# Session weights by a 0/1 product on TensorE, and the kernel tables, masks and lag products dealt out anew

**Profile.** The page is one execution under the profiler, slowest core; times in us unless marked ns, Lnnn a source line. Parts: engine busy times, 40 slices in busy tenths (PEclk is TensorE's granted clock), DMA queues, the critical chain, the costliest instruction groups (busy, mean ns, idle before and its releaser), DMA issues.

```text
span 203.3 us, 4157 instructions
## 1 busy us (share of the span) xinstructions
PE 165.8 (82%) x1633; PEld 86.4 (43%) x1644; DVE 129.5 (64%) x346; ACT 80.4 (40%) x117; POOL 72.2 (35%) x96
## 2 busy tenths in 40 slices
PE   0785977199999399988999999699999968989820
PEld 0221362144564143653544745399975642121100
DVE  4782788981669978799446473344474648888610
ACT  0379760025424035450353301400015517999900
POOL 5777700560431000620002600600677762473330
PEclk9997599759999999999999999999999999999995
DMA  3699998000005600055029999995699999278370
GB/s 63 194 289 303 361 370 212 2 2 3 0 9 200 208 2 3 0 206 210 6 33 308 349 347 349 357 342 209 203 235 400 410 407 393 75 218 354 117 285 14
DMA packets 31891, 40.90 MB, mean 201 GB/s; under 512 B 6368, under 2 KB 23808, under 8 KB 31872
## 3 DMA queue, kind: packets, MB, share of 16 engines
q1 hardware_dynamic: 27320, 27.49, 41.8%
q0 software_dynamic: 4096, 13.11, 17.8%
q10 hardware_dynamic: 456, 0.04, 0.2%
HBM read 27.96 MB, written 12.66 MB: 200 GB/s over the span
## 4 chain that ended last, share of the span: by engine, by line
PE 62%; DVE 16%; ACT 9%; issue 5%; ACTq 2%; DMA 1%; POOL 0%; DVEq 0%
PE duo L1114 17%; PE duo L1226 12%; PE duo L1247 6%; ACT hid L664 5%; PE duo L1123 5%; PE duo L1076 4%; PE duo L1067 3%; PE duo L1055 3%; PE duo L1165 3%; PE duo L1258 3%; ACT hid L575 2%; DVE tmask L754 2%; DVE c_t L761 1%; DMA bs_sb<-in_b_sess 1%; PE duo L1091 1%
## 5 line engine op out<-in xcount | busy, mean ns | idle before, releaser
L1114 PE MATMUL duo<-c_hi,wb 128*128 128x512 f16 x128 | 42.8, 390 | 0.5
L664 ACT ACTIVATE hid<-duo 128x1024 f32<-128x1024 f32 x32 | 31.0, 1021 | 30.1 <-PE duo L1247 29.1
L513 POOL TENSOR_TENSOR u_lo<-u,u_hi 128x512 bf16<-128x512 f32 x15 | 17.3, 1168 | 69.0 <-ACT u_hi L601 69.0
L575 ACT ACTIVATE hid<-duo,bias_h 128x512 f32<-128x512 f32 x32 | 19.6, 693 | 13.3 <-PE duo L1055 13.3
L1114 PE MATMUL duo<-c_lo,wb 128*128 128x512 bf16 x54 | 21.2, 393 | 0.0
L1114 PEld LDWEIGHTS duo<-c_hi,wb 128*128 128x128 f16 (+1 forms) x128 | 12.9, 101 | 16.6 <-issue 4.2
L601 ACT CAST u_hi<-u 128x512 f16<-128x512 f32 x16 | 9.9, 618 | 23.8 <-DVE u L880 23.6
L1076 PE MATMUL duo<-ident,c_t 128*128 128x128 f32 x64 | 10.7, 314 | 10.3 <-DVE c_t L761 10.3
L880 DVE SCALAR_TENSOR_TENSOR u<-duo,bb_col,u 128x512 f32<-128x512 f32 x16 | 11.5, 746 | 10.6 <-PE duo L1123 10.5
L467 POOL DMA_INDIRECT w_raw<-in_w_sess,row_w x16 | 15.8, 989 | 6.1 <-issue 4.6
L1258 PE MATMUL duo<-hid,down_sb 128*32 128x512 f32 x128 | 17.0, 605 | 1.0 <-ACT hid L664 1.0
(11 more groups left out here) (192 smaller groups left out, 306.9 us busy)
## 6 DMA issues: line engine op xcount, KB each, us to landing
x_sb<-in_x SPq DMA_DIRECT2D x16, 256.0 KB, 5.0
u<-in_x_steps SPq DMA_DIRECT2D x4, 1024.0 KB, 8.3
x_rows<-u SPq DMA_DIRECT2D x8, 512.0 KB, 5.5
x_sb<-k_rev SPq DMA_DIRECT2D x16, 256.0 KB, 6.5
toep<-k_rev SPq DMA_DIRECT2D x8, 256.0 KB, 4.8
y_rows<-c_hi SPq DMA_DIRECT2D x4, 512.0 KB, 5.7
toep<-in_w_base_t SPq DMA_DIRECT2D x1, 1024.0 KB, 7.5
ph<-k_rev SPq DMA_DIRECT2D x4, 256.0 KB, 5.9
```

The costliest lines, as they stand in the source:

```text
L513: nc.gpsimd.tensor_tensor(u_lo[:, i, :, b], u[:, g % 2, i], u_hi[:, i, :, b], ALU.subtract).then_inc(s_ul, 1)
L575: nc.scalar.activation(hid0[:, (4 * m + r) % 8, :], cond_banks(m)[r][:, :], ACT.Gelu, bias=bias_h[:, 4 * m + r:4 * m + r + 1]).then_inc(s_ ...
L664: nc.scalar.activation(hid1[:, 2 * v % 8:2 * v % 8 + 2, :], ps_u(v)[:, :, :], ACT.Gelu).then_inc(s_ug, 1)
L1114: mm(acc[:, :], w[:, k, P * i:P * (i + 1)], c[:, g % 2, k, :], start=(k == 0 and w is wb_hi and c is c0_hi), stop=False, skip_group_check= ...
```

**Timings so far.**

| | before |
|---|---|
| median of 3 runs | 208.6 us (206.89 to 208.82) |
| the profiled execution: time, span | 205.2 us, 203.3 us |
| TensorE (PE) busy | 165.8 us, 82% of the span |
| VectorE (DVE) busy | 129.5 us, 64% |
| ScalarE (ACT) busy | 80.4 us, 40% |
| GpSimd (POOL) busy | 72.2 us, 35% |
| chain that ended last | PE 62%, DVE 16%, ACT 9%, issue 5% |
| indirect loads of the session weights (POOL) | 16, of 989 ns each |

**Task.**

```python
# x: 16 x 4 = 64 sequences, 32 channels, 512 steps
# layer 0, conditioning: each sequence has a session (0..7) and a channel count
xm = x * cmask[:, :, None]
W = W_sess[session_ids]                       # (64, 32, 64)
h = gelu(einsum('bct,bch->bht', xm, W) + b_sess[session_ids][:, :, None])
c = (einsum('bht,hs->bst', h, W2) + b2[None, :, None]) * tmask[:, None, :]
# layer 0, a linear layer with top-2 routed low-rank additions over the 512 steps
x = x + (c @ W_base.T + b_base + lora(c))
# layer 1, a causal convolution along time; its kernel per channel is a sum of 64 damped turns
A = -exp(log_A_real) + 1j * A_imag;  dtA = A * exp(log_dt)[:, None]
Cs = C * (exp(dtA) - 1) / A
K = 2 * real(einsum('hn,hnl->hl', Cs, exp(dtA[:, :, None] * arange(512))))
y = (causal_conv(x * mask, K) + x * mask * D) * mask
# layer 1, 16 small two-layer heads over a permuted time axis, added to x
x = x + heads(y)
```

**Change tried.** The weights of the first four groups (sixteen batches) are no longer gathered: a table of all session weights (`w_tab`) is multiplied on TensorE by a 0/1 matrix (`pick`) that VectorE builds from sessions, channels and channel counts, and VectorE copies the product to `w_raw`. The gathers of the other twelve groups stay. The exponential of the kernel's rates becomes a Tanh on ScalarE with five short VectorE operations; phases, poles and decays stand in new places; the doublings and squares, masks and weights, and the upper powers move between the passes `g`; `kernel_lags` stands one linear product later in pass 2, with `first`, `second` and `turned` of step 7 later too. An early Gelu on one element stands ahead of the others, some transfers are issued in another order, and TensorE's warming products are split differently.

```diff
+            sp.dma_start(sc_all[:, :, :], ...).then_inc(s_all, 16)
+            for i in range(2):
+                sp.dma_start(x_sb[:, i, :], xg[i]).then_inc(s_x[i], 16)
             sp.dma_start(sc_w[:, :], ...).then_inc(s_idx, 16)
...
-            sp.wait_ge(s_wg[1], 16)
             sp.dma_start(ar_t, ...).then_inc(s_ar, 16)
# GpSimd
-            for i in range(NG):
+            for i in range(2 * NA, NG):
                 session_weights(i)
# ScalarE
+            act.dma_start(w_tab[:, :, :], w_sess.rearrange("(k e) c h -> (e c) k h", k=2)).then_inc(s_tab, 16)
...
-            for n in range(2):
-                act.wait_ge(s_wg[n], 16)
-                nc.scalar.activation(w_raw[:, n, :], w_raw[:, n, :], ACT.Copy, scale=cmask[:, n:n + 1]).then_inc(s_wa, 1)
+            def kernel_turns():
+                act.wait_ge(s_ka, 1)
+                nc.scalar.activation(ex, kre, ACT.Tanh, scale=0.5)
+                nc.scalar.activation(ksin[:, 0, :], ks[:, 5, 0:NST], ACT.Sin)
+                nc.scalar.activation(ksin[:, 1, :], ks[:, 5, 0:NST], ACT.Sin, scale=0.5).then_inc(s_kb, 1)
+            act.wait_ge(s_wz, 1)
+            nc.scalar.activation(tiny[:, :], warm[0:1, 0:1], ACT.Gelu)
...
             for n in range(2, 4):
                 cond_hi(n)
+            kernel_turns()
# VectorE
+            link(V.tensor_scalar(same_chan[:, :], t_row[:, 0:C], chan_of_p[:, 0:1], None, ALU.is_equal))
+            dve.wait_ge(s_all, 16)
+            for k in range(2):
+                link(V.tensor_scalar(hot[:, :, k, :], sc_all[...], float(-BPG * k), quad_of_p[:, 0:1], ALU.add, ALU.is_equal))
+                link(V.scalar_tensor_tensor(hot[:, :, k, :], sc_all[...], chan_of_p[:, 0:1], hot[:, :, k, :], ALU.is_gt, ALU.mult))
+            for i in range(NA):
+                V.tensor_tensor(pick[:, 2 * i:2 * i + 2]..., hot..., same_chan..., ALU.mult).then_inc(s_pick, 1)
...
+            def picked_weights(i):
+                dve.wait_ge(s_pw, i + 1)
+                V.tensor_copy(w_raw[:, 2 * i:2 * i + 2, :], bank[5 + i][:, 2 * HID * i:2 * HID * (i + 1)]...
+                              ).then_inc((s_wa, s_wm)[i], (1, 2)[i])
...
-            def kernel_exp():
-                link(V.tensor_scalar(kz[:, 0:NST], kre, -87.0, None, ALU.max))
-                exp_small(ks[:, 2, 0:NST], ksc[:, 0:NST], kz[:, 0:NST], ks[:, 0, 0:NST], ks[:, 1, 0:NST])
...
+            def kernel_decays():
+                dve.wait_ge(s_kb, 1)
+                link(V.tensor_scalar(exm2, ex, -1.0, 1.0, ALU.mult, ALU.add))
+                link(V.reciprocal(exm2, exm2))
+                link(V.scalar_tensor_tensor(em1, ex, 2.0, exm2, ALU.mult, ALU.mult))
+                link(V.tensor_scalar(ex, em1, 1.0, None, ALU.add))
+                V.tensor_scalar(exm2, ex, -2.0, None, ALU.mult).then_inc(s_ke, 1)
...
             for n in range(4):
                 steps_mask(n)
+            kernel_rates()
             for n in range(4, 6):
                 weights(n)
+            kernel_phases()
...
-            kernel_exp()
+            kernel_poles()
...
                     cond_masked(2 * m + j)
+                if g == 0:
+                    kernel_decays()
+                if g == 2:
+                    kernel_upper()
                 route_second(g)
                 for j in range(2):
                     cond_lo(2 * m + j)
+                route_weights(g)
+                if g == 1:
+                    doubled(1)
+                    square(2)
                 if g == 2:
                     kernel_lo()
-                route_weights(g)
                 turned_lo(g)
                 if g == 1:
-                    doubled(3)
+                    doubled(2)
...
                 if g < NT - 2:
-                    for n in range(2 * m + 4, 2 * m + 8):
+                    for n in range(2 * m + 6, 2 * m + 8):
                         weights(n)
                         steps_mask(n)
+                result(g, 3)
                 if g == 0:
                     dve.wait_ge(s_kf, 1)
                     square(0)
                     doubled(0)
                     square(1)
-                    doubled(1)
-                    square(2)
-                    doubled(2)
+                if g == 1:
+                    doubled(3)
+                    set_rows()
+                if g == 2:
                     dve.wait_ge(s_clen, 16)
                     V.tensor_tensor(lmask[:, :, :], ...)
-                if g == 1:
-                    kernel_upper()
-                    set_rows()
# TensorE
+            def session_products(i):
+                pe.wait_ge(s_pick, i + 1)
+                if i == 0:
+                    pe.wait_ge(s_tab, 16)
+                for n in (2 * i, 2 * i + 1):
+                    for k in range(2):
+                        last = mm(bank[5 + i][:, HID * n:HID * (n + 1)], pick[:, n, k, :], w_tab[:, k, :], start=(k == 0), stop=(k == 1))
+                last.then_inc(s_pw, 1)
...
                 turned(m)
-                if g == 2:
-                    kernel_lags()
                 linear_base(g, 1, range(KC))
+                if g < 2:
...
+                else:
+                    kernel_lags()
+                    low_rank_turned(g)
+                    linear_base(g, 2, range(KC))
+                    first(m + 1)
+                    for i in range(3):
+                        linear_lora(g, i)
+                    linear_base(g, 3, (0,))
+                    second(m + 1)
+                linear_base(g, 3, (1, 2, 3))
```

More of the change, by code:

```diff
@@ L70, in adaln_ffn_kernel @@
     NM = NG // 2
-    WARM = 16
+    WARM = 18
     KLEN = T + P
@@ L105, in adaln_ffn_kernel @@
         w_raw = sb("w_raw", [P, NG, HID])
+        sc_all = sb("sc_all", [P, BPG, 2 * NG], I32)
+        w_tab = sb("w_tab", [P, 2, HID])
+        same_chan = sb("same_chan", [P, C])
+        hot = sb("hot", [P, 2 * NA, 2, BPG])
         sid_e = sb("sid_e", [NS, B], I32)
@@ L178, in adaln_ffn_kernel @@
         squares = tables[:, 2560:2560 + 5 * 2 * C].rearrange("p (k c h) -> p k c h", k=5, c=2)
+        pick = tables[:, 0:2 * NA * 2 * P].rearrange("p (n k q) -> p n k q", n=2 * NA, k=2)
         skip_at = sb("skip_at", [1, NI])
@@ L184, in adaln_ffn_kernel @@
         warm = c0_hi[:, 1, 0, :]
+        tiny = sb("tiny", [1, 1])
         zeros = sb("zeros", [C, 2, P], F16)
@@ L256, in adaln_ffn_kernel @@
         s_wz = sem("s_wz")
+        s_all = sem("s_all")
+        s_tab = sem("s_tab")
+        s_pick = sem("s_pick")
+        s_pw = sem("s_pw")
         s_wa = sem("s_wa")
@@ L368, in _ @@
         def _(sp):
+            sp.dma_start(sc_all[:, :, :], bass.AP(tensor=sess_chan_by4.tensor, offset=0, ap=[[0, P], [2 * NG, BPG], [1, 2 * NG]])
+                         ).then_inc(s_all, 16)
+            xg = x.rearrange("(g b) c t -> g (b c) t", b=BPG)
+            for i in range(2):
+                sp.dma_start(x_sb[:, i, :], xg[i]).then_inc(s_x[i], 16)
             sp.dma_start(sc_w[:, :], bass.AP(tensor=sess_chan_by4.tensor, offset=0, ap=[[2 * NG, BPG], [0, C], [1, 2 * NG]])
                          ).then_inc(s_idx, 16)
+            for i in range(2, GPT):
+                sp.dma_start(x_sb[:, i, :], xg[i]).then_inc(s_x[i], 16)
             sp.dma_start(kai[:, :], bass.AP(tensor=a_im.tensor, offset=0, ap=[[0, 2], [NST, C], [1, NST]])).then_inc(s_kin, 16)
-            xg = x.rearrange("(g b) c t -> g (b c) t", b=BPG)
-            for i in range(GPT):
-                sp.dma_start(x_sb[:, i, :], xg[i]).then_inc(s_x[i], 16)
             sp.dma_start(seq_sb[:, :], seq_len.rearrange("(one b) -> one b", one=1).broadcast_to([P, B])).then_inc(s_seq, 16)
             sp.dma_start(kc[0:C, :, :], c_ri).then_inc(s_kci, 16)
-            sp.wait_ge(s_wg[1], 16)
             sp.dma_start(ar_t, low_router_t.rearrange("(k p) n -> p k n", p=P)).then_inc(s_ar, 16)
@@ L561, in _ @@
         def _(act):
-            act.dma_start(kz[:, 0:NST], bass.AP(tensor=log_a_re.tensor, offset=0, ap=[[0, 2], [NST, C], [1, NST]])).then_inc(s_kin, 16)
-            act.dma_start(kz[:, NST:NST + 1], bass.AP(tensor=log_dt.tensor, offset=0, ap=[[0, 2], [1, C], [1, 1]])).then_inc(s_kin, 16)
+            act.dma_start(w_tab[:, :, :], w_sess.rearrange("(k e) c h -> (e c) k h", k=2)).then_inc(s_tab, 16)
             act.dma_start(sid_e[:, :], sess_row.broadcast_to([NS, B])).then_inc(s_bs, 16)
@@ L568, in _ @@
                 act.dma_start(w2_sb[HID * i:HID * (i + 1), :], w2).then_inc(s_w2, 16)
+            act.dma_start(kz[:, 0:NST], bass.AP(tensor=log_a_re.tensor, offset=0, ap=[[0, 2], [NST, C], [1, NST]])).then_inc(s_kin, 16)
+            act.dma_start(kz[:, NST:NST + 1], bass.AP(tensor=log_dt.tensor, offset=0, ap=[[0, 2], [1, C], [1, 1]])).then_inc(s_kin, 16)
             def gelu(m, r):
@@ L632, in _ @@
                 cond_hi(n)
+            kernel_turns()
             for g in range(NT - 1):
                 m = 2 * g + 2
-                spread(g)
-                for j in range(2):
-                    cond_hi(2 * m + j)
```

(116 more changed lines are left out.)

4 lines of the change are left out of this document (removed).

**Forecast.** VectorE was taken to set the pace where the change acts. The terms 3.3 + 4.1 - 1 + 3 + 1 - 0.8 gave some 9.6 us, and perhaps a little from TensorE's clock: 198.6 us, range 194 to 203.

**Effect.** The edit saved 4.5% of the run time.

The changed kernel takes 194.69 us (median of 4 runs, 194.54 to 194.76); the kernel before, run beside it, 207.75 us (4 runs, 203.19 to 208.82). The kernel before has a slower state that some of its runs fell into, and the ratio, 0.955 (95% interval 0.9498 to 0.9602), is taken from its faster runs alone, so it is not the quotient of the two medians; it puts the kernel before near 203.9 us (194.69 / 0.955, an estimate).

What follows compares the result with a forecast made beforehand.

Steps and rivals of the forecast that it cites:

- a little for the clock: Whole kernel: perhaps a small extra gain, given no size, from TensorE's clock with fewer pauses.
- At the start: Ahead of the first c_t: VectorE's 3.77 us idle and some 2.5 us earlier waits, less new work, gain about 3.3 us.
- from 86 to 96 us: Stretch of the kernel before from 86 to 96 us: a gain of 1 us, under a ceiling of 1.2 us.
- The exponential's place: 25 to 39 us: the second exponential moves from VectorE to a Tanh on idle ScalarE, taking 4.1 us off c_t's path.
- the doublings: 59 to 71 us: doublings and a mask leave; a gain of 3 us, with TensorE's 3.8 us of idle as ceiling.
- the later part: Convolution and heads: moves along with the earlier gains, but loses 0.5 to 1 us, entered as 0.8, through late lag products.
- the term of the waits: Ahead of the first c_t: VectorE's 3.77 us of idle and some 2.5 us of earlier waits counted as gain.
- I expect the first products near 7 us: Kernel start: the 0/1 product needs no gather, so TensorE's first products, before at 12.47 us, would start near 7 us.
- two gathers and a mask: Kernel start, before the change: the first products were said to start at 12.47 us because they stood behind these.
- VectorE stays the limit: Kernel start: after a gain of about 3.3 us at c_t, VectorE would still set the pace.
- the decays: 25 to 39 us: 1.3 us of work now ahead of the second routing step and c_lo may give 1 us back.
- The later lag products: Later part: lag table stored some 3 us later within its stage, transfers behind it may run late; 0.5 to 1 us loss.

**Why the prediction was right in its sum, and wrong in its first term.**

**The total.** The prediction was 198.6 us, with 194 to 203 as its range: 9.6 us and a little for the clock less than the 208.6 us then known. Measured were 194.69 us against 207.75 us (ratio 0.955, interval 0.9498 to 0.9602). The gain was near the forecast: 9.2 us by the ratio, 10.5 us between the two profiled executions. The time itself lies 3.9 us under the forecast mainly because the forecast started from 208.6 us, and the ratio puts the kernel before near 203.9 us.

That the sum came out is luck in part, for its terms erred both ways. At the start 3.3 us was forecast and 0.44 came, and from 86 to 96 us it was 1 and 0.26. The exponential's place brought 4.56 us between the second and the fourth `c_t`, where 3.1 and a little for the clock were forecast; the doublings 3.50 us instead of 3; the later part 0.45 us instead of a loss of 0.8; and 0.74 us came between the first and the second `c_t`, which no term had.

**The main cause** is the work on the convolution's tables taken out of VectorE's list ahead of `c_t`, the tile that TensorE waited for. With the exponential, the doublings and the masks put back, and the 0/1 product kept, the kernel took 204.57 us, the same as the kernel before within 0.4% (ratio 0.9996, interval 0.9956 to 1.0036). With that work where the change put it and the gathers put back instead, it took 197.98 us. In the traces of before and after, TensorE's waits for `c_t` fell from 10.3 to 3.5 us.

**The start: forecast 3.3 us, measured 0.44 us at the first `c_t`**, the first of VectorE's masked copies (there is one pair of them for each of the steps 0 to 7). The forecast took VectorE's idle 3.77 us in front of `c_t` and some 2.5 us of earlier waits as gone, less 3 us of new work. VectorE's new work was smaller: it is busy for 12.40 us ahead of the first `c_t`, where it was 10.43, so 1.97 us. What failed is the term of the waits: its idle time there fell from 8.64 to 6.23 us, by 2.41 us and not 6.3, and 2.41 less 1.97 is the 0.44. New waits took the place of the old: 1.34 us for the session numbers, 0.77 us for the products with them, 1.78 us for the bias product behind those.

"I expect the first products near 7 us" failed as well: they came at 12.22 us, against 12.47 before. A product needs no gather, but it needs a matrix, and the matrix needs session numbers. Those landed at 4.51 us, VectorE needed until 6.99 us for the matrices, TensorE 3.68 us for 16 products, and further products stood behind those in TensorE's order. Nor had the old start been held by "two gathers and a mask": the masked weights were ready at 10.47 us, and TensorE was at its warming products until about 12.5. Earlier products would have brought little. In two traces where this code is the same they started at 10.55 and 10.99 us, and the first `c_t` still came at 18.31 and 18.73 us (18.63 in the kernel after), because VectorE worked at its own list until then (in both, its last wait ahead of that `c_t`, 0.88 and 1.02 us for the sequence lengths, ended before 11 us). That VectorE stays the limit was forecast, and was right.

With gathers put back in the changed kernel, the first convolution came 2.16 us later and the time was 197.98 us; but there two of the weight masks stood late in VectorE's list, so this doesn't show that the product is faster than gathers. With the table work put back and the product kept, at 204.57 us, no worth of the product is seen.

**The exponential: forecast 4.1 us less 1 for the decays; put back, it delays the first convolution by 6.12 us**, of which 2.75 us are the delay less the decays, 2.35 us TensorE's clock, and the other 1.02 us was lost in that trace ahead of the exponential's place. The mechanism was right, and so was the size of the delay: from the pair of `c_lo` that VectorE makes in front of the table work to the `c_t` of step 2 it took 10.90 us before (28.25 to 39.15) and 6.99 after (27.34 to 34.33), 3.91 us less. The clock was all but left out. The prediction counted VectorE's instructions and left "perhaps a little" for the clock. Before, TensorE stood still for 5.64 us waiting for `c_t`, and behind the pause it ran at a granted clock of 0.57 on average for 6.18 us, the low one of its levels (1.2 and 2.4 GHz) for most of it; after the change the pause is 1.74 us and the clock 1.00 (the first two lines are of before, the last is of after):

```profile
39.95 1.97 PE L1076 MATMUL duo<-ident,c_t 128*128 128x128 f32 x8 [5.64 <-DVE c_t L761]
```

```profile
39.95:46.13 6.18, 6.18 (x21) 3.25 (x21) 4.79 (x17) 1.26 (x3) 3.65 (x13) 0.57 0.00 1
```

```profile
35.14 1.31 PE L1132 MATMUL duo<-ident,c_t 128*128 128x128 f32 x8 [1.74 <-DVE c_t L809]
```

With the exponential back and 24 products of zeros in the pause, the clock stayed at 1.00, and from the `c_t` of step 2 to the first convolution it took 2.35 us less than without them. The Trainium skill, in "TensorE: Matmul & The Clock Gate", Part 1, says that the low clock is the resting state and activity lifts it; these traces agree: 0.55 behind a pause of 5.65 us, 1.00 when that pause was filled.

**The decays** did cost what was forecast, about 1 us: behind the step 2 transposes TensorE now waits 0.87 us for `c_lo` and 0.43 us for `hw`, which VectorE makes behind the decays, and from the `c_t` of step 2 to that of step 3 it takes 12.06 us, where it took 10.93 with the decays gone and the clock kept at 1.00 by the products of zeros. The faster clock more than paid for it: before, the same stretch took 12.98 us. The Tanh and two Sines on ScalarE cost the end nothing: they and two table loads were over at 30.92 us, and ScalarE then stood idle for 6.74 us; a third load, for the next Gelu, ended at 40.13 us, 0.89 us before that Gelu's input came from TensorE. In the Trainium skill, "ScalarE activation tables: per-element evaluation and per-set limits", section "What a function is on this engine", a switch of sets costs one load of 1283 ns; the trace has 1.28 us for each.

**The doublings: forecast 3 us, measured 3.50 us.** From the transposes of step 3 to those of step 4 TensorE took 16.51 us before (54.14 to 70.65) and 13.01 after (48.40 to 61.41), 3.50 us less. Two doublings, a square and the lag mask put back alone made the first convolution 3.48 us later, 2.92 us of it behind the place where they were put, and the kernel took 199.27 us. The ceiling that the forecast took from TensorE's idle time in that stretch, 3.8 us, held: `c_t` itself came 4.32 us sooner there, and what lies above the ceiling only had it ready before TensorE took it up.

**The stretch from 86 to 96 us: forecast 1 us, measured 0.26** (TensorE is 9.50 us ahead at the transposes of step 6 and was 9.24 us ahead at those of step 4). **The later lag products: forecast 0.8 us of loss, none measured**: from the transposes of step 6 to the first convolution it took 36.93 us before and 36.48 after, and from there to the end 71.4 and 70.95 us. The store of the lag table did come later within its stage, by 2.14 us (9.23 us behind the step 6 transposes, 7.09 before). But the transfers behind it, which the prediction feared, held up nothing: in both traces TensorE waits 1.50 us in front of the first convolution, and it waits for ScalarE's `u_hi`.

**Do the parts add up?** Put back one at a time they delay the first convolution by 6.12, 3.48 and 2.16 us, 11.8 in all, where the two kernels differ by 9.95. But 1.02 us of the first and 0.56 us of the second were lost in those traces ahead of the work put back. Without them the sum is 10.2 us, near the 9.95. What is left is less than the traces differ from each other, so no overlap of the parts is shown. The smaller moves (phases, poles, upper powers, the lag products, the order of transfers) have no run of their own.

**What to carry to other kernels.**

Before costing an engine that waits, look at what it really waits for: the session products of the kernel before stood behind warming products and not behind their gathers. Where it waits for a tile, list everything that the producing engine does ahead of that tile in program order; work that can stand behind it, or on an engine that idles there, is the gain, at up to its full length. A pause of TensorE costs more than its length when the granted clock falls behind it: compare the time of the same products at the clock before and behind the pause, and add it to the price of the delay. And when a slow load is replaced by a computation, follow the new chain from its own first load to the use, and count the new waits that it brings on the engine that sets the pace: here they were 3.89 us (1.34, 0.77 and 1.78).

**What the runs showed that was not expected.**

- Useless work made the kernel faster: 24 products of zeros (5.34 us of TensorE) in the pause ahead of the step 2 transposes took it, with the exponential on VectorE, from 201.35 to 198.35 us; 2.35 us of this is seen in the traces behind that pause, where the clock stayed at 1.00.
- The small load of session numbers to all partitions (64 KB) took 3.8 us from issue to landing at the very start, as the first of its queue; the new chain starts with it, and VectorE waited 1.34 us for it.
- The clock column may mislead at the very start. In the kernel after it shows 1.00 from the start, while the weight loads of the warming products, one to a product of 512 columns, start 0.43 us apart, the distance at the low clock (0.22 us behind, at 1.00). The 16 products with the 0/1 matrices took 3.68 us there and 2.04 us in the trace of the run with the doublings back, where the code up to them is the same; the low clock would explain the difference, but no column shows it.
